# A graph network on one core: the attention maximum found in the split of the counts instead of a stage of its own

## What was changed

Order: the load of x, its transposition and the projection now come before the split. `row_s` and `row_d` give way to one tile `wide` (4 heads x 3200 columns in each partition).

In the split, B is 2. ACT's copy of the edge also sums what it copies (the degree is then the difference of neighbouring sums); ACT makes the mask from the counts in their first orientation, in BF16. DVE's `lower` keeps, for each head and target column, the least of mask minus source score over the source nodes of one partition, with the score of the window's source node as a scalar of each partition; it runs for the window before, after the subtractions of the present one.

In the projection only the destination rows remain, four output rows at once, and are stored to HBM (`rows`). In `attention_max` PE transposes `wide`, DVE takes the minimum over what were partitions, and SP then overwrites `wide` by five transfers that spread the stored rows over all partitions.

```diff
-def split_counts(nc, d, k):
-    B = 3
+def split_counts(nc, d, k, least):
+    B = 2
...
+            def lower(t, b):
+                dve.wait_ge(masks_made, t + 1)
+                first = isinstance(t, int) and t == 0
+                if not first:
+                    dve.wait_ge(lowered, t * H)
+                for h in range(H):
+                    own = k.col_s[:, bass.ds(t * H + h, 1)]
+                    if first:
+                        ins = nc.vector.tensor_scalar(least[:, h, 0:NC], masked[b][:, :], own, None, ALU.subtract)
+                    else:
+                        ins = nc.vector.scalar_tensor_tensor(least[:, h, 0:NC], masked[b][:, :], own, least[:, h, 0:NC], ALU.subtract, ALU.min)
+                    ins.then_inc(lowered, 1)
             def step(t, b, kk):
...
-                dve.wait_ge(cnt_ready, t + 1)
-                nc.vector.tensor_reduce(k.degree[:, bass.ds(t, 1)], cnt[b][:, 0:NC], AX.X, ALU.add).then_inc(degree_ready, 1)
+                if used(kk) or b:
+                    lower(t - 1, (b - 1) % B)
             ring(dve, W, B, step)
+            dve.wait_ge(edge_ready, W)
+            nc.vector.tensor_tensor(k.degree[:, 1:W], total[:, 1:W], total[:, 0:W - 1], ALU.subtract)
+            nc.vector.tensor_copy(k.degree[:, 0:1], total[:, 0:1])
+            lower(W - 1, (W - 1) % B)
...
-                nc.scalar.copy(edge[b][:, :], cum[b][:, NC - QC:NC]).then_inc(edge_ready, 1)
+                nc.scalar.activation(edge[b][:, :], cum[b][:, NC - QC:NC], ACT.Copy, accum_out=total[:, bass.ds(t, 1)]).then_inc(edge_ready, 1)
+                act.wait_ge(cnt_ready, t + 1)
+                if used(kk):
+                    act.wait_ge(lowered, (t - B + 1) * H)
+                nc.scalar.activation(masked[b][:, :], cnt[b][:, 0:NC], ACT.Relu, bias=big[:, :], scale=-BIG).then_inc(masks_made, 1)
...
-def attention_project(nc, p, d, k, xT, row_s, row_d):
+def attention_project(nc, p, d, k, xT):
...
             sp.dma_start(d.lhs.rearrange("w p f -> p w f"), lhs[:, :, :]).then_inc(lhs_out, 16)
-            sp.wait_ge(lhs_out, 16)
+            sp.wait_ge(row_ready, NCH)
+            sp.dma_start(d.rows, rows[:, :]).then_inc(lhs_out, 16)
+            sp.wait_ge(lhs_out, 32)
...
-            for r in range(2 * H):
-                for c in range(NCH):
-                    if r:
-                        pe.wait_ge(row_ready, (r - 1) * NCH + c + 1)
-                    nc.tensor.matmul(ps[:, c, 0:CH], (head_s if r < H else head_d)[:, r % H, :],
-                                     xtT[:, c * CH:(c + 1) * CH], start=True, stop=True).then_inc(row_summed, 1)
+            for c in range(NCH):
+                nc.tensor.matmul(ps[0:H, c, 0:CH], head_d[:, :], xtT[:, c * CH:(c + 1) * CH], start=True, stop=True).then_inc(row_summed, 1)
...
-            for h in range(H):
-                c.link(nc.vector.tensor_scalar(head_s[:, h, :], flipped["att_src"][:, :], ge[:, h:h + 1], None, ALU.mult))
-                c.link(nc.vector.tensor_scalar(head_d[:, h, :], flipped["att_dst"][:, :], ge[:, h:h + 1], None, ALU.mult))
+            c.link(nc.vector.tensor_scalar(head_d[:, :], ge[:, 0:H], flipped["att_dst"][:, 0:1], None, ALU.mult))
...
-def attention_max(nc, d, k, row_s):
+def attention_max(nc, d, k, wide):
+    GW = 5
...
+            for w in range(W):
+                if w >= 8:
+                    pe.wait_ge(least_found, w - 7)
+                for h in range(H):
+                    mm = nc.tensor.transpose(ps[:, w % 8, h * P:(h + 1) * P], wide[:, h, w * P:(w + 1) * P], k.ident[:, :])
+                mm.then_inc(turned, 1)
...
+            for g in range(0, W, GW):
+                sp.wait_ge(turned, g + GW)
+                sp.dma_start(wide[:, :, g * P:(g + GW) * P], d.rows[:, g * P:(g + GW) * P].partition_broadcast(P)).then_inc(rows_in, 16)
+            sp.wait_ge(rows_in, 16 * (W // GW))
...
+            for w in range(W):
+                dve.wait_ge(turned, w + 1)
+                nc.vector.tensor_reduce(k.amax[:, w * H:(w + 1) * H], ps[:, w % 8, :].rearrange("p (h n) -> p h n", n=P), AX.X,
+                                        ALU.min).then_inc(least_found, 1)
+            dve.wait_ge(least_found, W)
+            c.link(nc.vector.tensor_tensor(z[:, :], k.col_d[:, :], k.amax[:, :], ALU.subtract))
...
-        split_counts(nc, d, k)
...
+                turn(nc, k, k.x, xT, "turn_x")
+                attention_project(nc, p, d, k, xT)
+            split_counts(nc, d, k, wide)
+            attention_max(nc, d, k, wide)
```

More of the change, by code:

```diff
@@ L757, in split_counts @@
         cntT = [m.sb(f"cntT{b}", [P, NP]) for b in range(B)]
+        masked = [m.sb(f"masked{b}", [P, NC], BF16) for b in range(B)]
+        total = m.sb("total", [P, W])
+        big = m.sb("big", [P, 1])
         ps = m.ps("ps", [P, G, 512])
@@ L765, in split_counts @@
         turned_copied = m.sem("turned_copied")
-        degree_ready = m.sem("degree_ready")
+        masks_made = m.sem("masks_made")
+        lowered = m.sem("lowered")
         cnt_out = [m.sem(f"cnt_out{b}", pool_dma=True) for b in range(B)]
@@ L801, in _ @@
             nc.vector.memset(edge[B - 1][:, :], 0.0).then_inc(padding_set, 1)
-            dve.wait_ge(padding_set, B + 1)
+            nc.vector.memset(big[:, :], BIG).then_inc(padding_set, 1)
+            nc.vector.memset(least[:, :, NC:NP], BIG).then_inc(padding_set, 1)
+            dve.wait_ge(padding_set, B + 3)
+            def lower(t, b):
[10 more added lines that the diff above has]
+                    ins.then_inc(lowered, 1)
             def step(t, b, kk):
@@ L810, in step @@
                     dve.wait_ge(turned, (t - B + 1) * G)
-                    dve.wait_ge(degree_ready, t - B + 1)
                 nc.vector.tensor_tensor(cnt[b][:, 0:QC], cum[b][:, 0:QC], edge[(b - 1) % B][:, :], ALU.subtract).then_inc(first_ready, 1)
@@ L834, in _ @@
         def _(act):
+            act.wait_ge(padding_set, B + 2)
             def step(t, b, kk):
@@ L913, in attention_project @@
         ge = m.sb("ge", [P, H + 1])
-        head_s = m.sb("head_s", [P, H, P])
-        head_d = m.sb("head_d", [P, H, P])
+        head_d = m.sb("head_d", [P, H])
+        rows = m.sb("rows", [H, NP])
         xt = m.sb("xt", [P, NP])
@@ L979, in _ @@
                                      bias=flipped["bias"][:, 0:1]).then_inc(xtT_ready, 1)
[L980 to L983, removed]
+            for c in range(NCH):
+                act.wait_ge(row_summed, c + 1)
+                nc.scalar.copy(rows[:, c * CH:(c + 1) * CH], ps[0:H, c, 0:CH]).then_inc(row_ready, 1)
         @block.vector
@@ L1031, in _ @@
             nc.vector.tensor_scalar(lhs[:, :, 10 * HW + H:10 * HW + 2 * H], cs, 0.2, None, ALU.mult).then_inc(lhs_ready, 1)
-def attention_max(nc, d, k, row_s):
+def attention_max(nc, d, k, wide):
+    GW = 5
     with ExitStack() as ctx:
         m = Core(nc, ctx, "amax")
[L1043 to L1048, removed]
-        z = m.sb("z", [P, W * H])
[L1050 to L1055, removed]
+        z = m.sb("z", [P, W * H])
+        ps = m.ps("ps", [P, 8, 512])
+        turned = m.sem("turned")
+        least_found = m.sem("least_found")
+        rows_in = m.sem("rows_in")
@@ L1056, in attention_max, with _ @@
         dve_step = m.sem("dve_step")
         block = ctx.enter_context(nc.Block())
+        @block.tensor
+        def _(pe):
+            for w in range(W):
[4 more added lines that the diff above has]
+                mm.then_inc(turned, 1)
         @block.sync
         def _(sp):
[L1061 to L1076, removed]
+            for g in range(0, W, GW):
+                sp.wait_ge(turned, g + GW)
+                sp.dma_start(wide[:, :, g * P:(g + GW) * P], d.rows[:, g * P:(g + GW) * P].partition_broadcast(P)).then_inc(rows_in, 16)
@@ L2124, in build @@
         k.amax = m.sb("amax", [P, W * H])
+        d.rows = nc.dram_tensor("rows", (H, NP), F32).ap()
         d.lhs = nc.dram_tensor("lhs", (W, P, k.LHS), F32).ap()
@@ L2132, in build @@
             mm = Core(nc, inner, "att")
-            row_d = mm.sb("row_d", [P, H, NP])
+            wide = mm.sb("wide", [P, H, NP])
             with ExitStack() as deep:
[L2135 to L2141, removed]
+                xT = Core(nc, deep, "att").sb("xT", [P, NP])
+                turn(nc, k, k.x, xT, "turn_x")
+                attention_project(nc, p, d, k, xT)
+            split_counts(nc, d, k, wide)
+            attention_max(nc, d, k, wide)
             with ExitStack() as deep:
@@ L2147, in build @@
                     pr, nr = pos_row[:, :, 0:n * P], neg_row[:, :, 0:n * P]
-                    attention_rows(nc, k, row_d, pr, nr, w0, n)
+                    attention_rows(nc, k, wide, pr, nr, w0, n)
                     attention_sum(nc, d, k, pr, nr, w0, n)
```

## The computation

```python
xt = (x @ W.T + bias).reshape(n, H, C)
alpha_src = jnp.sum(xt * a_src, axis=-1)
alpha_dst = jnp.sum(xt * a_dst, axis=-1)
row, col = (edge_index[0], edge_index[1])
alpha = alpha_src[row] + alpha_dst[col]
alpha = jax.nn.leaky_relu(alpha, NEG_SLOPE)
amax = jax.ops.segment_max(alpha, col, num_segments=n)
ex = jnp.exp(alpha - amax[col])
denom = jax.ops.segment_sum(ex, col, num_segments=n)
alpha = ex / (denom[col] + 1e-16)
msg = xt[row] * alpha[..., None]
out = jax.ops.segment_sum(msg, col, num_segments=n)
```

## Baseline

| | us |
|---|---|
| median of 3 runs | 7392.13 |
| lowest, highest | 7384.77, 7396.45 |
| the profiled execution | 7385.58 |
| its span | 7383.9 |
| from the split's first load to the rows stage | 753.4 |
| of it: split, load of x, turn, projection, maximum | 302.6, 12.7, 6.4, 77.1, 354.6 |

### Its profile

One profiled execution on the slowest core, in us unless ns is written; L12 is line 12 of the kernel. 1 busy time (PEld: TensorE's weight loads), 2 busy tenths in 40 slices (PEclk: granted clock), 3 DMA queues, 4 the chain that ended last, 5 costly groups with the idle time before them and its releaser, 6 DMA issues. The chain is left out here.

```text
span 7383.9 us, 136988 instructions
## 1 busy us (share of the span) xinstructions
PE 5061.5 (69%) x29737; PEld 3371.0 (46%) x29737; DVE 4644.6 (63%) x11367; ACT 3229.9 (44%) x9253; POOL 3275.7 (44%) x3737
## 2 busy tenths in 40 slices
PE   8300004776450078788898999996999996999995
PEld 4100001222430033334444777775777775777774
DVE  9300005998649999892201777776777775777776
ACT  0000003555332178681000566664666664666664
POOL 2777773110100000000000777775777775777774
PEclk9655557999675599899999999998999998999998
DMA  0000001112963221126675777776777776777775
GB/s 17 2 2 2 2 2 45 72 74 92 410 236 131 86 72 67 55 70 224 215 263 198 184 188 185 185 185 149 181 187 186 185 186 152 185 187 186 185 185 127
DMA packets 943707, 1023.08 MB, mean 139 GB/s; under 512 B 134596, under 2 KB 818113, under 8 KB 924252
## 3 DMA queue, kind: packets, MB, share of 16 engines
q1 hardware_dynamic: 810732, 732.74, 33.4%
q0 software_dynamic: 127664, 286.49, 14.9%
q10 hardware_dynamic: 5184, 2.38, 0.1%
HBM read 714.11 MB, written 414.33 MB: 153 GB/s over the span
## 5 line engine op out<-in xcount | busy, mean ns | idle before, releaser
L1816 POOL DMA_INDIRECT hop_tail_rows<-nodes,hop_tail_at x2496 | 2366.6, 948 | 2824.7 <-DVE hop_tail_at L1964 2078.3
L1922 ACT ACTIVATE hop_ex<-hop_ps_logit,hop_neg_max 128x128 f32<-128x128 f32 x2496 | 882.4, 366 | 804.3 <-DVE hop_neg_max L1992 747.2
L342 POOL DMA_INDIRECT slots<-sort_rec,sort_pos_i x806 | 777.5, 965 | 379.3 <-issue 245.5
L2022 DVE SCALAR_TENSOR_TENSOR hop_state<-hop_state,hop_scale,hop_ps_sum 128x128 f32<-128x128 f32 x2496 | 862.1, 345 | 67.4 <-PE hop_ps_sum L1865 1.1
L1865 PEld LDWEIGHTS hop_ps_sum<-hop_rt,hop_exT 128*128 128x128 f32 x4992 | 652.5, 192 | 310.7 <-issue 150.7
L1879 PE MATMUL hop_ps_logit<-hop_right,hop_left 128*128 128x128 f32 x4992 | 723.1, 288 | 0.0
L1858 PE MATMUL hop_ps_right<-hop_rtT,graph_kw 128*128 128x512 f32 x1248 | 691.0, 636 | 0.9 <-ACT hop_rtT L1909 0.9
L2003 DVE TENSOR_TENSOR hop_rt<-hop_tail_rows,hop_ps_rel 128x512 f32<-128x512 f32 x624 | 429.3, 688 | 402.2 <-DMA hop_tail_rows<-nodes,hop_tail_at 372.5
L1266 PE MATMUL asum_ps<-asum_e_all,asum_lhs 128*99 128x416 f32 (+3 forms) x1600 | 574.6, 503 | 153.4 <-DVE asum_e_all L1229 153.4
L1879 PEld LDWEIGHTS hop_ps_logit<-hop_right,hop_left 128*128 128x128 f32 x4992 | 604.2, 191 | 141.3 <-issue 141.3
L1865 PE MATMUL hop_ps_sum<-hop_rt,hop_exT 128*128 128x128 f32 x4992 | 661.0, 276 | 6.1 <-ACT hop_exT L1914 6.1
(11 more groups left out here) (447 smaller groups left out, 9989.6 us busy)
## 6 DMA issues: line engine op xcount, KB each, us to landing
state<-hop_state SPq DMA_DIRECT2D x624, 258.0 KB
hop_left<-left SPq DMA_DIRECT2D x2496, 64.0 KB
cum<-count_cum POOLq DMA_DIRECT2D x368, 391.0 KB
layers_cnt<-cnt SPq DMA_DIRECT2D x75, 1562.5 KB, 6.8
hop_kinds<-type_rows SPq DMA_DIRECT2D x207, 384.0 KB
cntT<-split_cntT POOLq DMA_DIRECT2D x25, 1600.0 KB, 31.8
hop_tail_rows<-nodes,hop_tail_at POOLq DMA_INDIRECT x2496
split_cum<-cum SPq DMA_DIRECT2D x25, 1564.0 KB, 22.8
```

Of the source, the lines that this page charges most:

```text
L342: pool.indirect_dma_start(d.slots, bass.IndirectOffsetOnAxis(ap=pos_i[:, j:j + 1], axis=0), rec[:, j, :].bitcast(I32), None).then_inc(scat ...
L1816: pool.indirect_dma_start(tail_rows[b][:, j, :], None, table_rows, bass.IndirectOffsetOnAxis(ap=tail_at[b][:, j:j + 1], axis=0)).then_inc( ...
L1922: act_ex = nc.scalar.activation(ex[s.slot(2)][:, at], ps_logit[s.slot(2)][:, at], ACT.Exp, bias=neg_max[s.slot(2)][:, u:u + 1], accum_out= ...
L2022: nc.vector.scalar_tensor_tensor(state[b][:, u, 0:D], was, scale[n][:, u:u + 1], ps_sum[s.slot(SUMS)][:, u * D:(u + 1) * D], ALU.mult, ALU ...
```

## Measured

Run time went down by 2.9%.

The changed kernel takes 7171.43 us (median of 4 runs, 7170.98 to 7174.31), the kernel before 7388.64: a ratio of 0.9706, 95% interval 0.9689 to 0.9722. The forecast was 7186 in a range of 7162 to 7225. The profiled execution of the changed kernel has a span of 7172.3 us, 211.6 less than the 7383.9 of before.

What follows compares the result with a forecast made beforehand. Bound by DMA in the split and DVE in the maximum; the moved stretch falls from 753.4 to 550.4 us. The 203 us gain leaves 7182.6 of 7385.6; splitting the 6.5 us median difference gives 7186, range 7162 to 7225.

Steps and rivals of the forecast that it cites:

- The mechanism: Split: the maximum's vector work is laid beside the transfers; 12.0 us of transfers hide beneath 17.6 us of DVE per window.
- The gain of the moved stretch: From the load of x to the end of the maximum: 753.4 us become 550.4, a gain of 203 us.
- the signs: Profile expected after: window 17.4 to 18 us, split's DMA share near 0.7, projection 63 to 66 us, maximum some 25.
- Load, turn and start of the split: Stages before DVE's split work: load of x 12.7 us, turn 6.4, first load's issue to first subtraction 7.3.
- The pass: Split, DVE: one subtract-and-minimum over 3128 columns takes 3.47 us, at 1.042 ns a column.
- half rate: Rival for the new pass in the split: about double cost, 313 us more, 7499 us; chance 3%.
- DVE's part of the split: DVE's sum over 25 windows: subtractions, passes, window 0 and new waits, 434 us, 17.6 us a window.
- window 0: Split: its four passes have only one tensor source, 1.85 us each, 7 us for the four.
- Rival A: Split: two buffers stall because stores land as late as before; 18.5 us a window, 22 us more, 7208; chance 10%.
- Rival C: Split: the 16-bit operand makes the pass up to half faster, 154 us less, 7032 us; chance 1%.
- Projection: Projection stage: 64.5 us instead of 77.1, a gain of some 12.6, ended by the store of lhs.
- Maximum: Maximum stage: 25 us instead of 354.6, with 17 us on DVE, ended by the five spreading transfers.

Runs made afterwards that it cites:

- the FP32 run: The changed kernel with the mask in FP32, so that the combined pass has two FP32 sources: 7172.64 us.
- the last version: The changed kernel with a 16-bit minimum, the spread moved into the split and the combined pass taken apart into subtraction and minimum: 7100.55 us (4 runs).
- the 16-bit version: The changed kernel with the running minimum in a BF16 tile of its own, all operands of the pass 16-bit: 7174.33 us.

## Review

### Why the prediction was right, and where its terms missed

The mechanism held: the transfers run beneath the passes, and DVE sets the window. The gain of the moved stretch was forecast at 203 us and is 214. Three of the signs missed: the window is 17.07 us and not 17.4 to 18, the projection lies just above 63 to 66 us, and the DMA share is not near 0.7 but 0.83 (1950 to 2300 us). The bytes are as forecast: at 289 GB/s they are 0.72 of the 400 of the earlier trace rows, so the share did not fall in proportion to them; why stays open.

- Load, turn and start of the split, 12.7 + 6.4 + 7.3: 12.5 + 6.4 + 6.9.
- The pass: forecast 3.47 us, measured 3470 ns. The Trainium skill's half rate for two sources that are not BF16 (Vector Engine (DVE) Microarchitecture Reference, Points that are easy to get wrong) is contradicted by the FP32 run.
- DVE's part of the split: forecast 434 us, measured 422.2 (1914.60 to 2323.12 + 13.64). This term was mis-sized by 12 us, in its small pieces: the step from the first subtraction to the passes was read off the start of the old reduction, 3.75 us, and is 3.53 (2101.02 for L830 to 2104.55); the last pass of a window does not end before the next subtraction begins, so four cost 13.54 (2104.55 to 2118.09), not 13.66; and the 0.2 us allowed for new waits are nothing, as the window of 17.07 is the sum of the two. Over 25 windows these make 5.5, 3 and 5 us; window 0 gave back 1: three of its passes took 1.84 us where 1.85 was forecast, one 2.81 (last section).
- Rival A: no wait for a store is left on DVE, and the landing times that spoke for it went from 31.8 to 9.1 us.
- Rival C was priced beyond its floor: 6.4 us less a window would be 11.2, below the 12.0 of the transfers. It did not occur.
- Projection: forecast 64.5 us (2209 less 2144.3 is 64.7), measured 66.3. What missed in this execution is that everything behind the head tables would be 2 us earlier. The stage is at lhs after 1890.79 - 1841.40 = 49.4 us, where it took 50.4: DVE saved its 2 us, but PE did the xt products at 359 instead of 331 ns each; the granted clock in the ten us from there was 0.66 instead of 0.77. The earlier start is not the reason: in the run with two FP32 sources PE starts as early (17.3 us into the stage), takes 332 ns at 0.76 and lhs is issued after 48.5 us, as forecast. Why the clock differs between executions stays open. The landing of lhs was sized too small: 16.9 us against the 16.3 assumed, and 16.5 to 17.5 in the runs of the experiments, in which the stage lasts 65.0 to 66.8 us.
- Maximum: forecast 25 us, ended by the spreading transfers; measured 24.7, and the run with the spread elsewhere shows that they end it. Their issue (4.5 us in, forecast 4.6) fits as well.

The forecast time of 7186 was 15 us above the median. 11 of them are the terms above. The forecast also took 3 us for the distance between the profiled execution and the median, which in the new runs went the other way (7174.31 against 7171.43). The 2.6 us lost in the later stages stay without a cause; the runs differ there by up to 15.

### What to carry to other kernels

Where a stage full of transfers stands beside one full of vector work, price the merged stage as the larger of two sums per window, and read the new floor before the gain: here 17.07 on DVE against 12.49 on the DMA. A combined instruction is not the cheapest form if its parts have faster ones: with 16-bit operands, two steps took 10.9 us where one combined pass for each head took 13.6. The landing time of a transfer in a full queue tells how many buffers are in it, not what the transfer costs.

### What the runs showed of the hardware that was not expected

- The combined pass takes 3470 ns for 3128 columns with sources in FP32, mixed and all 16-bit. A minimum of two 16-bit sources takes 5039 ns for 9384 columns, 0.54 each; a subtraction with a scalar 1027 ns from 16 to 16 bits and 1840 from 16 to 32 bits (medians). The Trainium skill (VectorE: DVE Perf Modes, The perf-mode tier table) gives a two-source operation on BF16 half the time of FP32. These runs agree (0.54 ns a column against the 1.04 of the earlier trace rows); the combined pass is not helped by its types.
- POOL's part in a store slows beside the one-source subtraction, and the subtraction beside it. In the last version L797 takes 1262 ns (median) and is issued while L824 runs; in the kernel after the same issue (L791) takes 577 ns beside the combined pass. In the split that kernel runs one-source subtractions only for window 0, and there its time line shows:

```profile
1925.54 2.81 DVE L818 TENSOR_SCALAR att_wide<-split_masked,all_col_s 128x3128 f32<-128x3128 bf16 x1
1926.76 1.72 POOL L791 DMA_DIRECT2D cnt<-split_cnt  x1
...
1928.28 1.83 DVE L818 TENSOR_SCALAR att_wide<-split_masked,all_col_s 128x3128 f32<-128x3128 bf16 x1
```

The subtraction that starts while POOL is issuing (L794 runs from 1924.87 to 1926.77) takes 2.81 us instead of 1.84, and L791 then 1.72 us, the longest of its 25. In the 16-bit version the subtractions of window 0 are over at 1924.1 us, and the same L791, issued at 1925.23, takes 0.58. The Trainium skill (SBUF — State Buffer, Who interferes with whom) says that one-source operations in two-port modes hold a port pair that POOL needs; the times of both engines agree with it. It costs nothing in the last version, as POOL waits some 5 us before each of its stores.
